# Twelve of sixteen column groups of an FFN's first layer by Strassen's seven products

## The edit

The 32 blocks are taken as 16 pairs, and the host lays out a pair's two weight pieces so that each holds the four quarters (two blocks by two interleaved halves of the features) side by side. Pairs 0, 1, 14 and 15 are computed as before. In the other twelve a pair, its two blocks by both halves of tokens, is made of seven products of 8 matmuls each. Products 1, 6, 7 and 4 add up in one bank; ScalarE copies that bank out after 1, 6 and 7, and VectorE adds a copy to the bank of product 2, 3 or 5, in PSUM, before relu and square. The sums of rows (`xs`) are made once, by GpSimd; the sums of weights by GpSimd for every pair, eight operations of 128x512. ScalarE's Sign takes the place of GpSimd's clip for pieces 8 to 31. Operands of the layer are fp16 instead of bf16. Room is made by a ring of three buffers in place of four in this stage, six weight buffers in place of eight, and by all eight tiles of x1 (before: four) being stored to DRAM and read back for the second layer's residual.

```diff
-    _s = _p % 5 if _p < N5 else (0, 1, 2, 5)[(_p - N5) % 4]
+    _s = _p % 5 if _p < N5 else (_p - N5) % 3
     SLOT[_it], PRIOR[_it] = _s, _user[_s]
     _uses[_s] += 1
     _user[_s] = _it
     LAND[_it] = 16 * _uses[_s]
+DOWN_SLOT = (2, 3, 6, 7, 4, 5, 0, 1)
+def wslot(n):
+    return n % 6 if n < 32 else DOWN_SLOT[(n - 32) % 8]
+FAST = range(2, 14)
+SIGNED = range(2 * FAST[0] + 4, 2 * FAST[-1] + 6)
+PRODUCTS = {1: (("q", 0), ("x", 0, 0)), 2: (("q", 1), ("x", 0, 1)), 3: (("s", 2), ("x", 1, 1)),
+            4: (("q", 3), ("t", 3)), 5: (("s", 0), ("t", 0)), 6: (("s", 1), ("t", 1)), 7: (("q", 2), ("t", 2))}
...
-    x1_dram = nc.dram_tensor("x1_dram", [4 * P, D], F32,
+    x1_dram = nc.dram_tensor("x1_dram", [OWN * P, D], F32,
...
-        xqA = at("xqA", OWN * D, BF16, R_Q)
+        xqA = at("xqA", OWN * D, FP16, R_Q)
...
+        wqh = [at(f"wqh{i}", D, FP16, R_K + 4096 * i) for i in range(6)]
+        wsm = [at(f"wsm{i}", 1536, FP16, (R_I if i < 2 else R_K + 24576) + 3072 * (i % 2)) for i in range(4)]
+        xs = [at(f"xs{i}", 4096, FP16, R_Y + 8192 * i) for i in range(4)]
+        part = [at(f"part{i}", 512, F32, o_) for i, o_ in enumerate((R_I + 6144, R_I + 12800))]
...
+        A_BANK, B_BANK, D_BANK, E_BANK = (4, 5), 0, 1, 2
+        def PART_OF(g, m):
+            return {1: 0, 7: 0, 6: 1}[m]
+        SQUARED = [(kb, half) for half in range(2) for kb in range(4)]
+        for g_ in FAST:
+            SQUARED += [(2 * g_ - 2, 1)] * (g_ - 1 in FAST) + [(2 * g_, 0), (2 * g_ + 1, 1), (2 * g_ + 1, 0)]
+        SQUARED += [(2 * FAST[-1], 1)] + [(kb, half) for half in range(2) for kb in range(28, 32)]
+        assert len(set(SQUARED)) == len(SQUARED) == 64
+        TURN_OF = {block: i for i, block in enumerate(SQUARED)}
...
+        def rounded(e, n):
+            if n in SIGNED:
+                e.wait_ge(act4_, c("act", "wq", n))
+            else:
+                e.wait_ge(pool4_, c("pool", "wq", n))
...
+                def wsums(g):
+                    both = (2 * g, 2 * g + 1)
+                    if g - 2 in FAST:
+                        p.wait_ge(pe4_, c("pe", "p", g - 2, 3))
+                    elif g - 1 in FAST:
+                        p.wait_ge(spilled[5], 16)
+                    a11, a12, a21, a22 = ([wqh[n % 6][:, q * 512:(q + 1) * 512] for n in both] for q in range(4))
+                    s1, s2, s4 = ([wsm[n % 4][:, k * 512:(k + 1) * 512] for n in both] for k in range(3))
+                    for k, (out, one, other, op) in enumerate(((s1, a21, a22, ALU.add), (a21, a11, a21, ALU.subtract),
+                                                               (s2, a22, a21, ALU.subtract), (s4, a12, s2, ALU.subtract))):
+                        for i, n in enumerate(both):
+                            if k == 0:
+                                rounded(p, n)
+                            else:
+                                p.wait_ge(pool4_, c("pool", "s", k - 1, n))
+                            p.tensor_tensor(out[i], one[i], other[i], op=op).then_inc(pool4_, 1)
+                            c.up("pool", "s", k, n)
+                def xsums(t):
+                    p.wait_ge(dve3, c("dve3", "xT", t + 4))
+                    p.wait_ge(act3, c("act3", "xT", t + 4))
+                    if t == 0:
+                        for i in range(4):
+                            p.wait_ge(spilled[i], 16)
+                    b11, b21, b12, b22 = (ap3(xqA, (t + 4 * half) * D + odd * P, [[OWN * D, P], [2 * P, 8], [1, P]])
+                                          for half in range(2) for odd in range(2))
+                    t1, t2, t3, t4 = (ap3(xs[i], t * P, [[4096, P], [512, 8], [1, P]]) for i in range(4))
+                    p.tensor_tensor(t1, b12, b11, op=ALU.subtract).then_inc(pool4_, 1)
+                    c.up("pool")
+                    own()
+                    p.tensor_tensor(t2, b22, t1, op=ALU.subtract).then_inc(pool4_, 1)
+                    c.up("pool")
+                    p.tensor_tensor(t3, b22, b12, op=ALU.subtract).then_inc(pool4_, 1)
+                    c.up("pool")
+                    own()
+                    p.tensor_tensor(t4, b21, t2, op=ALU.subtract).then_inc(pool4_, 1)
+                    c.up("pool", "xs", t)
...
+                xsums(0)
+                xsums(1)
+                clip(4)
+                clip(5)
+                xsums(2)
+                xsums(3)
+                wsums(FAST[0])
+                clip(6)
+                clip(7)
+                for g in FAST[1:]:
+                    wsums(g)
+                for n in range(32, NPC):
...
+                def product(g, m):
+                    weights, rows = PRODUCTS[m]
+                    bnk = A_BANK[g % 2] if m in (1, 6, 7, 4) else D_BANK if m == 2 else B_BANK
+                    if m == 1:
+                        e.wait_ge(dve4_, c("dve", "h", 2 * g - 3, 0) if g - 2 in FAST else c("dve", "h", g - 2, 0))
+                    elif m == 2:
+                        e.wait_ge(dve4_, c("dve", "h", 2 * g - 2, 0) if g - 1 in FAST else c("dve", "h", 3, 0))
+                    elif m == 5:
+                        e.wait_ge(dve4_, c("dve", "h", 2 * g - 2, 1) if g - 1 in FAST else c("dve", "h", 2, 0))
+                    elif m == 3:
+                        e.wait_ge(dve4_, c("dve", "sum", g, 22))
+                    else:
+                        e.wait_ge(act4_, c("act", "part", g, {6: 1, 7: 6, 4: 7}[m]))
+                    if m == 6 and g == FAST[0]:
+                        e.wait_ge(pool4_, c("pool", "xs", 3))
+                    for k in range(8):
+                        n, k2 = 2 * g + k // 4, k % 4
+                        if k2 == 0:
+                            if m <= 2:
+                                rounded(e, n)
+                            elif m == 6:
+                                e.wait_ge(pool4_, c("pool", "s", 2, n))
+                            elif m == 3:
+                                e.wait_ge(pool4_, c("pool", "s", 3, n))
+                        at0 = weights[1] * 512 + k2 * P
+                        w_ = (wqh[n % 6] if weights[0] == "q" else wsm[n % 4])[:, at0:at0 + P]
+                        if rows[0] == "t":
+                            x_ = xs[rows[1]][:, k * 512:(k + 1) * 512]
+                        else:
+                            x_ = ap3(xqA, rows[1] * 4 * D + (2 * k + rows[2]) * P, [[OWN * D, P], [D, 4], [1, P]])
+                        i = e.matmul(bank(bnk), w_, x_, start=m in (1, 2, 5) and k == 0,
+                                     stop=k == 7, skip_group_check=True)
+                    i.then_inc(pe4_, 1)
+                    c.up("pe", "p", g, m)
...
+                for g in FAST:
+                    product(g, 1)
+                    if g == FAST[0]:
+                        product(g, 2)
+                        product(g, 6)
+                    else:
+                        product(g - 1, 3)
+                        product(g, 6)
+                        product(g, 2)
+                    product(g, 7)
+                    product(g, 5)
+                    product(g, 4)
+                product(FAST[-1], 3)
+                for half in range(2):
+                    for kb in range(28, 32):
+                        up(kb, half)
...
+                def summed(g, which):
+                    m, copy, src, dst = {11: (2, 1, D_BANK, D_BANK), 12: (3, 6, B_BANK, B_BANK),
+                                         22: (5, 7, B_BANK, E_BANK), 21: (4, 0, 0, 0)}[which]
+                    kb, half = 2 * g + which // 10 - 1, which % 10 - 1
+                    if which == 21:
+                        square(kb, half, A_BANK[g % 2])
+                        return
+                    v.wait_ge(pe4_, c("pe", "p", g, m))
+                    v.wait_ge(act4_, c("act", "part", g, copy))
+                    if which == 22:
+                        own()
+                    done(v.tensor_tensor(bank(dst), bank(src), part[PART_OF(g, copy)][:], op=ALU.add), "sum", g, which)
+                    own()
+                    square(kb, half, dst)
...
+                for j in range(8):
+                    if j in (1, 3, 7):
+                        wint(6 + j // 2 - j // 7)
+                    if j == 0:
+                        xcopy(7)
+                    plain(j % 4, j // 4)
+                    if j == 5:
+                        v.wait_ge(pe4_, c("pe", "sd"))
+                        wmean("sd", sdnv, rsdnv, done, own, "sd")
+                done(v.tensor_copy(idenf[:], iden))
+                for g in FAST:
+                    if g - 1 in FAST:
+                        summed(g - 1, 12)
+                    else:
+                        wint(2 * g + 5)
+                    summed(g, 11)
+                    wint(2 * g + 6)
+                    summed(g, 22)
+                    summed(g, 21)
+                    wint(2 * g + 7)
+                summed(FAST[-1], 12)
...
-                    if t >= 4:
```

(117 more changed lines are left out.)

131 lines of the change are left out of this document (60 added, 71 removed).

## The program it belongs to

```python
x = layernorm(x + attention(x))          # x: (2, 4096, 2048) float32
def act_quant(x):                        # 8 bits, a scale for each row
    s = 127 / max(abs(x), axis=-1);  return clip(round(x * s), -127, 127) / s
def weight_quant(w):                     # three levels, one scale for the matrix
    s = mean(abs(w));  return clip(round(w / s), -1, 1) * s
h = act_quant(x) @ weight_quant(w_up).T          # 2048 -> 4096
h = square(relu(h))
out = act_quant(h) @ weight_quant(w_down).T      # 4096 -> 2048
result = layernorm(x + out)
```

## The kernel as it stood

| | |
|---|---|
| time, median of 3 | 1067.97 us (1067.74 to 1068.52) |
| profiled execution, its own time | 1068.78 us |
| its span, slowest core (5) | 1067.1 us |
| busy: TensorE matmul / VectorE / ScalarE / GpSimd | 982.8 / 678.0 / 475.5 / 282.5 us |
| first layer's matmuls on core 5, first to last start | 607.5 to 832.9 us |
| chain that ended last: TensorE / DMA / VectorE | 81% / 6% / 5% |

### Profiler output for the unedited kernel

One profiled execution on the slowest core, in us unless ns is written; L12 is line 12 of the kernel. 1 busy time (PEld: TensorE's weight loads), 2 busy tenths in 40 slices (PEclk: granted clock), 3 DMA queues, 4 the chain that ended last, 5 costly groups with the idle time before them and its releaser, 6 DMA issues.

```text
span 1067.1 us, 16761 instructions; the slowest of 8 cores (1049.6 to 1067.1 us)
## 1 busy us (share of the span) xinstructions
PE 982.8 (92%) x5248; PEld 472.3 (44%) x5248; DVE 678.0 (64%) x986; ACT 475.5 (45%) x541; POOL 282.5 (26%) x172
## 2 busy tenths in 40 slices
PE   1678878999999999999999999999999999999996
PEld 1566644444333333334444444444444444444442
DVE  0478867676667667654888875555557997442444
ACT  1056566788899998994344111111111641000001
POOL 1777543121222222200010022222224214422200
PEclk9899868888999999999999999999999999999999
DMA  9999911888799999966788554444446804744033
GB/s 277 345 338 333 342 43 43 270 266 277 253 312 300 290 274 322 307 207 189 275 285 283 195 192 142 144 152 155 158 158 220 289 36 162 271 151 140 33 158 158
DMA packets 33634, 233.35 MB, mean 219 GB/s; under 512 B 3728, under 2 KB 4880, under 8 KB 5648
## 3 DMA queue, kind: packets, MB, share of 16 engines
q1 hardware_dynamic: 30672, 220.75, 61.4%
q10 hardware_dynamic: 2736, 10.49, 2.8%
q0 software_dynamic: 144, 1.05, 0.3%
HBM read 219.69 MB, written 12.58 MB: 218 GB/s over the span
## 4 chain that ended last, share of the span: by engine, by line
PE 81%; DMA 6%; DVE 5%; issue 4%; ACT 2%; POOL 1%; DVEq 0%; SPq 0%; ACTq 0%; POOLq 0%
PE ps L803 19%; PE ps L890 16%; PE ps L624 12%; PE ps L648 11%; PE ps L749 9%; DMA ring<-x_pc 6%; PE ps L860 4%; PE ps L664 3%; PE ps L504 2%; ACT e L1427 1%; DVE ring L1153 1%; DVE hTi L1258 1%; PE ps L686 1%; PE ps L576 1%; PE ps L554 1%
## 5 line engine op out<-in xcount | busy, mean ns | idle before, releaser
L1427 ACT ACTIVATE e<-ps,negB 128x1024 bf16<-128x1024 f32 (+2 forms) x288 | 289.3, 1040 | 44.5 <-PE ps L624 31.2
L469 POOL TENSOR_SCALAR wq<-ring 128x2048 bf16<-128x2048 int32 x64 | 127.0, 1994 | 410.1 <-DVE ring L1153 198.6
L803 PE MATMUL ps<-xqA,wq 128*128 128x512 bf16 x1024 | 222.0, 379 | 1.2 <-ACT xqA L1460 1.2
L624 PE MATMUL ps<-q,kf 128*128 128x512 bf16 (+1 forms) x576 | 173.4, 377 | 13.8 <-ACT e L1427 8.6
L648 PE MATMUL ps<-e,zt 128*128 128x512 bf16 (+1 forms) x576 | 169.6, 378 | 2.9 <-ACT e L1427 2.3
L890 PE MATMUL ps<-wq,hT 128*128 128x512 bf16 x768 | 165.9, 379 | 0.0
L803 PEld LDWEIGHTS ps<-xqA,wq 128*128 128x128 bf16 x1024 | 100.1, 98 | 121.3 <-issue 1.6
L458 POOL CAST wob<-ring 128x2048 bf16<-128x2048 f32 x32 | 61.0, 1908 | 231.0 <-DMA ring<-wo_pc 108.8
L1491 ACT ACTIVATE rl<-ps 128x512 f32<-128x512 f32 x64 | 38.2, 597 | 179.2 <-PE ps L803 163.4
L890 PEld LDWEIGHTS ps<-wq,hT 128*128 128x128 bf16 x768 | 75.1, 98 | 90.6
L749 PE MATMUL ps<-wp,q 128*128 128x512 bf16 x512 | 112.3, 379 | 0.0
(11 more groups left out here) (160 smaller groups left out, 1028.5 us busy)
## 6 DMA issues: line engine op xcount, KB each, us to landing
ring<-w_pc SPq DMA_DIRECT2D x128, 1024.0 KB, 7.1
ring<-x_pc SPq DMA_DIRECT2D x32, 1024.0 KB, 13.6
ring<-wo_pc SPq DMA_DIRECT2D x32, 1024.0 KB, 10.0
out_own<-y SPq DMA_DIRECT2D x7, 1024.0 KB, 4.0
y<-x_own SPq DMA_DIRECT2D x5, 1024.0 KB, 10.2
y<-x_dram ACTq DMA_DIRECT2D x4, 1024.0 KB, 9.7
x_dram<-yt ACTq DMA_DIRECT2D x3, 1024.0 KB, 11.5
yt<-x_own SPq DMA_DIRECT2D x2, 1024.0 KB, 23.7
```

Of the source, the lines that this page charges most:

```text
L469: p.tensor_scalar(wq[n % 8][:], ringi[SLOT[("wf", n)]][:], 1.0, -1.0, op0=ALU.min, op1=ALU.max).then_inc(pool4_, 1)
L624: i = e.matmul(ps[:, at0 + o_:at0 + o_ + w], Kf[:, ko:ko + P], rhs, start=True, stop=not p_.diag)
L803: i = e.matmul(bank(bnk), wq[n % 8][:, k % 4 * 512 + b * P:k % 4 * 512 + (b + 1) * P], ap3(xqA, half * 4 * D + k * P, [[OWN * D, P], [D, 4 ...
L1427: a.activation(E[k % 3][:, 0:p_.width], ps[:, at0:at0 + p_.width], AF.Exp, scale=CSC, bias=negB[:, p_.n:p_.n + 1]).then_inc(act2, 1)
```

## Timing with the edit

Change in run time: +2.6%.

The changed kernel takes 1094.31 us (median of 4, 1090.3 to 1096.8) against 1067.86 us: 1.0263 times the time before, 95% interval 1.0202 to 1.0325. It is slower, where 1058 us had been forecast. In both profiled executions the slowest core was granted a lower clock ahead of the change (from 100 to 300 us 0.80 and 0.87 on core 5 before, 0.83 and 0.84 on core 0 after, where core 0 before and core 2 after had 0.97 and 1.00) and came some 10 us late to the projection; so chips are not compared in microseconds.

What follows compares the result with a forecast made beforehand. The prediction took TensorE to be the limit in the first layer. From 1068 us it took 20.8 for fewer matmuls and added 5 for VectorE, 5 for the start and 1 for room: 1058 us, range 1050 to 1070.

Steps and rivals of the forecast that it cites:

- 96 matmuls less are 20.8 us, all on the path: First layer, twelve pairs: seven products of 8 matmuls replace 64, a pair takes 12.1 instead of 13.9 us, saving 20.8 us.
- VectorE's sums, each with a relu to wait for, cost 5 us: Twelve pairs: three sums and waits for ScalarE's relu make VectorE's pair 12.7 us against TensorE's 12.1, costing 5 us.
- a possibility of 0.3 us a scaling: Twelve pairs: VectorE's work per pair, 12.4 us with sums and waits, becomes 13 us if its weight scaling slows.
- The start costs 5 us more: Start of the twelve pairs: GpSimd's row sums, two clips and six weight sums delay dependent products, two waits costing 5 us.
- Spilling and one ring buffer fewer cost 1 us: Room made for the change: more spilling and one ring buffer fewer may cost 1 us.
- At worst, sums at half speed: 14.4 us of weight sums set the pair, 1090 us: Twelve pairs: GpSimd's sums at half speed beside VectorE, start 29 us longer, about 1090 us; slower was given 0.09.

## Review

### Why the prediction was wrong

**The main cause.** GpSimd's sums cost the twelve Strassen pairs 30.2 us, more than the 20.8 us that 96 fewer matmuls give. With the row and weight sums left out and all else kept, these pairs took 147.6 instead of 177.8 us, and the kernel 0.9931 (0.9910 to 0.9952) of the time before instead of 1.0263 (1.0202 to 1.0325), each against the kernel before on its own chip. With the row sums alone left out they took 158.0 us, so the row sums cost 19.8 and the weight sums 10.4 us. The row sums did it at the start of the twelve pairs, through what waited in and behind GpSimd's queue; the weight sums did it in every pair after that, by slowing VectorE's weight scaling.

**"96 matmuls less are 20.8 us, all on the path": right.** Without the sums a pair took 12.22 us, against 56 matmuls at 0.2168 us, or 12.14, and TensorE stood idle 1.4 us in all twelve. Nothing in the seven products themselves is slow.

**"VectorE's sums, each with a relu to wait for, cost 5 us": wrong in its reason, and too small; what made the pairs longer cost 10.4 us.** VectorE does stand 0.92 us for ScalarE at each of the three sums, where the forecast had 0.75 (21.1 us for 23 of them in 100 us), and each sum took the forecast 0.69 us, but with three copies and three sums in place, and no sums on GpSimd, TensorE set the pair again at 12.22 us. What made the pair 13.23 us, over 1 us above TensorE's own, was VectorE's weight scaling: 1782 ns on the mean in the steady part, 1277 once the weight sums of pairs 4 to 13 were left out, with a pair back at 12.22 us. VectorE and GpSimd hindered each other where both worked in SBUF; VectorE's work on PSUM kept its 0.68 and 0.69 us. The forecast had it as a possibility of 0.3 us a scaling and had not asked which of VectorE's operations run beside GpSimd's. (The Trainium skill, "SBUF — State Buffer", section "Who interferes with whom", says that an operation of VectorE in a two-port mode, for which it names tensor_scalar as a candidate, and one of GpSimd keep each other out of a port pair for a whole instruction. The trace agrees: in the steady part a scaling beside two sums took 2.12 us, and the second of these sums 2.13 instead of 1.13; and one scaling that began beside four queued sums took 5.50 us and ended 1.1 us after the last of them.)

**"The start costs 5 us more": the step that failed most; it cost 20.8 us.** From ScalarE's first copy of a bank in pair 2 to that in pair 3 the changed kernel took 32.2 us, and 11.4 with all sums left out. The forecast had counted what stands in GpSimd's queue ahead of the first product that needs a weight sum, and that wait came near its size, 5.6 us. What else hung on the queue it put at nothing. Piece 6's clip stood behind the second half of the row sums and the weight sums of pair 2, some 29 us of work; its ring buffer could not be loaded until the clip was done; VectorE waited 17.0 us for piece 9, with the sum that TensorE needed behind it in the same queue; and TensorE stood idle 10.9 us. With pieces 6 and 7 signed by ScalarE instead, this chain went, the start took 21.8 us and the twelve pairs 168.4 instead of 177.8. The clock took a share: behind the idle 5.6 us 8 matmuls took 3.46 us, and behind the idle 10.9 us, where the granted clock was 0.50, the 1.2 GHz level, for 5 us, they took 3.57, against 1.89 at the full clock. With the chain gone, the other 10.4 us of the start were the wait for the weight sums, 6.6 us, and 3.7 us of three products behind it at the lower clock. All of it went with the row sums: with these alone left out the start took 11.5 us.

The row sums were also priced too low: sixteen of them took 38.1 us of GpSimd and not 28.8. The forecast scaled a row of the kernel before that it read as an addition; there GpSimd multiplies a bf16 tensor by itself, 3.6 us for 2048 numbers, 1.76 ns each. A row sum of 1024 took 2.1 us at the least, 2.07 ns for each number, and up to 3.0 us; a weight sum of 512 took 1.13 us at the least, 2.2 ns each. The rows differ in operands, type and length, and which of these counts was not tried; a nearer row stood in the same trace, 1024 float32 numbers multiplied by a second tensor in 2.00 us, 1.95 ns each (L439 of the kernel before). (The Trainium skill, "GPSIMD Engine Reference", section "4.1 Engine selection", puts GpSimd at about half of VectorE's speed for two inputs and near line rate for one. The trace agrees with the difference between them: the clip with one input took 1.89 us for 2048, 0.92 ns each.)

**"Spilling and one ring buffer fewer cost 1 us": too small, and worked out from no row.** The projection ahead of the layer took 124.1 instead of 117.5 us. Three buffers and eight stores and reads, put alone into the kernel before, took it to 122.4 us and the whole to 1.0189 (1.0160 to 1.0219), by late weight pieces at the end of the first layer as well. Giving the fourth buffer back without the sums left the projection at 124.8 us and only steadied the end. By elimination the stores are left to carry the projection's 5 to 7 us; they were not run alone, and by what way is open. The second layer's later groups took 167.6 instead of 165.6 us in every form of the changed kernel, with and without the sums, and 165.6 with the room alone; of these 2 us TensorE waits 1.9 for a clip of GpSimd, where it waited for none before, and why that clip is late was not pursued.

**"At worst, sums at half speed: 14.4 us of weight sums set the pair, 1090 us".** The time was near by luck, for the way was another. Weight sums took about 11 us of a pair, and GpSimd still waited 2.3 us in each for TensorE: it did not set the pace by its own length, but by slowing VectorE, which did. The start waited 20.8 us longer and not 29, by the held ring buffer for one half; and the projection and the pairs before and after the twelve, which are not in this rival, lost 11.6 us.

Put together for the slowest cores of the two profiled executions, 1067.1 and 1088.7 us, the difference of 21.6 us is: stages ahead of the projection -1.2, projection +6.4, first layer +16.4 (-20.8 by fewer matmuls, +32.0 lost in the twelve pairs, +5.2 in the pairs before and after them), second layer +0.5, the end -0.5.

### What to carry to other kernels

Before work is moved to GpSimd, look up which operations of VectorE run beside it in SBUF and price both again: here two scalings of 1.28 us in each pair became 1.78 us, and the pair went from 12.22 to 13.23 us. Price an operation from a row of the same size and kind: sums of 1024 numbers scaled from a multiplication of 2048 came out at 1.8 us and took 2.1 to 3.0. And follow a late engine's queue to what it holds: a clip behind 29 us of sums held a buffer, the buffer a load, the load a queue, and that queue TensorE.

### What the runs showed of the hardware

VectorE's scaling of 128x2048 float32 numbers in SBUF took 1.28 us with GpSimd idle, 2.12 us beside two sums of GpSimd in the steady part of the twelve pairs, and once 5.50 us beside four that stood in a row; in the steady part the second sum took 2.13 us instead of 1.13. TensorE was granted 1.00 from 640 to 652 us. Behind an idle stretch of 5.6 us, which ended at 652.6 us, it was granted 0.79 on the mean of 8 us, then 0.62 over 11 us in which it worked 0.5 us, 0.50 in the 5 us after them, and 0.99 in the next 14 us of full work.
